# A recurrent layer on eight cores: x loaded by pairs and normalised by quarters, and the last two output products from high and low parts

## The chip, the cores and the metric

One Trainium2 chip, 8 cores. The metric is the device time in microseconds of the slowest core for one execution.

## The reference, cut to what matters

For x of 1024 rows by 512 the layer computes x + s * g, all in fp32. xn is x with each row freed of its mean and divided by its deviation.

```python
proj = xn @ in_proj_w.T                  # gate 8192 | hidden, B, C 10240 | dt 128
hBC  = silu(causal_conv4(hBC) + conv_b)  # per channel, over the rows
dt   = clip(softplus(dt + dt_bias), 0, 100)
Y    = state_space_scan(hs * dt, A = -exp(A_log), B, C) + hs * D
gg   = Y * silu(gate)                    # in 8 groups of 1024 channels
gg   = gg * rsqrt(mean(gg * gg) + 1e-5)  # the mean over a group
s    = (gg * norm_w) @ out_proj_w.T
g    = silu((silu(xn @ W_gate.T) * (xn @ W_up.T)) @ W_down.T)
out  = x + s * g
```

## The kernel before, in words

Each core computes 128 of the 1024 rows of the result. It holds a window of 1024 rows that ends with its own 128 (rows ahead of the start are zeros), so it needs nothing from other cores. The window is held transposed as `xn_hi` and `xn_lo`: a value's part that fits the fast form of fp32 matmul (`fp32r`), and the rest. A product is then three such matmuls: high by high, low by high, high by low. Weights come as a stream of tiles of 128x512, two to a DMA, into `raw`, a ring of four pairs; ScalarE copies a tile into `w_hi` (L551), GpSimd subtracts for `w_lo` (L447), both rings of 9 tiles.

**The order.** Each engine has its own queue, written by hand and run strictly in order; semaphores with constant counts connect them. TensorE runs 72 slots (8 groups of 9 tiles of channels), each with a projection over the whole window (L1165), and beside them jobs into two further banks, given by the tables in `job` (gate products, the scan's products, `turn` of the gated values, `out` products). After the slots come the last jobs, written out one by one. The convolution is on ScalarE (L616) and VectorE (L1008), the silu on ScalarE (L689) and VectorE (L1017).

**The opening.** x comes as 8 blocks of 128 rows, 256 KB each: blocks 0, 2, 4, 6 on SP's queue (`load_x`, L380) with the first pair of weights between 2 and 4, blocks 1, 3, 5, 7 on ScalarE's queue (L557). SP then waits for block 6 and issues the five small parameter loads (L397 to L402) and the weight pairs 1, 2, 3 (L391). VectorE takes statistics of blocks 0 to 3 (L795), their mean and variance (L800 to L806), GpSimd raises the variances to -0.5 (`powers`, L442), ScalarE normalises block 0 in two steps (`centre` L563, `scale` L568) and VectorE blocks 1 to 3 (L811). TensorE turns them (`turn_x`, L1138), ScalarE copies the high parts (L577), VectorE subtracts for the low ones (L818). The second half goes the same way, with block 7 on ScalarE. Between and behind them TensorE multiplies the window, half by half, with the weights of the step sizes dt and of tile 0 (`half_pass`, L1180). ScalarE splits the weight pairs 1 to 3 as they come, then copies the product of dt (L703), TensorE turns that copy (L1204), and the projections of the slots follow.

**The end.** TensorE's last jobs in order: turn of the last tile (L1320), the scan's products (`diag` L1269, `past` L1261), turn of the gated values of the last group's first half (L1274), two products of the hidden layer's output (`hidden_down`, L1306, fp32, no split), turn of the second half (L1274), five more of L1306, and the last two `out` products, h = 0 and h = 1 (L1291). All others are of split parts; these two multiply plain fp32: 4 matmuls of 128x128 by 128x512 for h = 0, and for h = 1 4 by 128x256 for each half of the columns. Their weights, `weights_out`, come in two loads of 1 MB into `cum_rows` (`last_out`), the first at tile 70 of the stream, the second (L420) when the last decays are read and SP has issued the late weights behind it. ScalarE has the squares of the gated values (`square`, L696) there: that of the first half as soon as GpSimd's `gated_y` (L476, L479) made it. VectorE overwrites `gy` for the second half (L1089, L1091), for which it waits for that square, then evacuates the turns (L970) and adds the squares up (L1024). GpSimd's pow gives the group's factor (L504). When h = 0 is done VectorE adds it (L1105), multiplies with the feed-forward part (L1108), adds x (L1112), and takes each half of h = 1 as it comes (L1117, L1120), which is stored by half.

Of the kernel before, what the change touches and what calls it, by code (L numbers as in the profile page):

```python
# [23 lines left out]
F32 = mybir.dt.float32  # L24
F32R = mybir.dt.float32r
ALU = mybir.AluOpType
# [4 lines left out]
P = 128  # L31
S, HID = 1024, 512
# [28 lines left out]
BY_ACT = (0, 7)  # L61
# [114 lines left out]
def build_program():  # L176
# [5 lines left out]
    x = dram("x", [S, HID])  # L182
# [10 lines left out]
    with ExitStack() as ctx:  # L193
# [49 lines left out]
        def whole(t):  # L243
# [4 lines left out]
        x_rows = [t[:, k * 512:(k + 1) * 512] for t in (u[0], u[1], th, whole(x_dt)) for k in range(2)]  # L248
# [7 lines left out]
        x_own = seg[0]  # L256

# [6 lines left out]
        x_in = [sem(f"x_in{k}") for k in range(ST)]  # L264
# [29 lines left out]
        ff_tanh, ht_mm, ht_set, down_mm, out_mm, end_dve, fin_act, fin_dve = (sem(n) for n in (  # L294
            "ff_tanh", "ht_mm", "ht_set", "down_mm", "out_mm", "end_dve", "fin_act", "fin_dve"))
# [81 lines left out]
        def _(sp):  # L377
            def load_x(zs):
                for z in zs:
                    sp.dma_start(x_rows[z], x[z * P:(z + 1) * P, :]).then_inc(x_in[z], 16)  # L380
# [12 lines left out]
            load_x(range(0, ST // 2, 2))  # L393
            load_weights(0)
            load_x(range(ST // 2, ST, 2))
            sp.wait_ge(x_in[ST - 2], 16)
# [25 lines left out]
            sp.dma_start(x_own[:, :], x[OWN:S, :]).then_inc(own_in, 16)  # L422
# [7 lines left out]
        def _(pool):  # L430
# [8 lines left out]
            def powers(n2):  # L439
                zs = slice(n2 * ST // 2, (n2 + 1) * ST // 2)  # L440
                pool.wait_ge(var_eps, n2 + 1)
                pool.tensor_tensor(rstd[:, zs], var[:, zs], power[:, zs], ALU.pow).then_inc(powed, 1)  # L442
# [12 lines left out]
            powers(0)  # L455
            split_lows(slot_weights(0)[:2])
            powers(1)
# [83 lines left out]
            gated_y(G - 1, 0)  # L541
            group_rstd(G - 1)

        @block.scalar
        def _(act):
# [10 lines left out]
            for z in range(1, ST, 2):  # L556
                act.dma_start(x_rows[z], x[z * P:(z + 1) * P, :]).then_inc(x_in[z], 16)  # L557

            act.wait_ge(filled, 2)
            act.activation(g_sum[:, :], power[:, 0:1], ACT.Identity).then_inc(table_set, 1)  # L560
            def centre(z):
                act.wait_ge(mean_set, 1 + z // (ST // 2))
                act.activation(x_rows[z], x_rows[z], ACT.Identity, bias=neg_mean[:, z:z + 1]).then_inc(centred, 1)  # L563

            def scale(z):
                act.wait_ge(powed, 1 + z // (ST // 2))
# [13 lines left out]
            x_high(range(ST // 2))  # L580
            split_high(first_slot[1])
            for z in BY_ACT[1:]:
                centre(z)
            for z in BY_ACT[1:]:
                scale(z)
# [112 lines left out]
            for s in range(TILES):  # L698
# [67 lines left out]
                if 1 <= s < TILES - 1:  # L766
# [12 lines left out]
                           scale=0.5).then_inc(ht_set, 1)  # L779
            weighed_high(TILES - 1)  # L780
            square(G - 1, 0)
            square(G - 1, 1)
            job_read(act, "gate", G - 1, 1)
# [4 lines left out]
        def _(dve):  # L788
# [3 lines left out]
            def statistics(zs):  # L792
                for z in zs:
                    dve.wait_ge(x_in[z], 16)
# [26 lines left out]
            statistics(range(half))  # L821
            variances(range(half))
            negate_means(range(half))
            dve.wait_ge(powed, 1)
            normalise(range(1, half))
# [7 lines left out]
            dve.wait_ge(powed, 2)  # L833
# [262 lines left out]
            sum_squares(G - 1, 1)  # L1096

# [26 lines left out]
        def _(pe):  # L1124
# [5 lines left out]
            def turn_x(zs):  # L1130

                for z in zs:
                    if z in BY_ACT:
                        pe.wait_ge(scaled, BY_ACT.index(z) + 1)
                    else:
                        pe.wait_ge(normed, z)
# [88 lines left out]
            def do_job(b, s):  # L1225
# [50 lines left out]
                if kind == "out":  # L1276
# [4 lines left out]
                    else:  # L1281
                        job_read(pe, "turn", g, h)
                        lhs = turned if h == 0 else y_diag[:, :].rearrange("p (i t) -> p i t", i=HT)
                        pe.wait_ge(last_out_in[h], 16)
                        pe.wait_ge(flip_out, TILES)
                        for n2 in range(h + 1):
# [3 lines left out]
                            for i in range(HT):  # L1290
                                last = mm(dst[:, :], lhs[:, i, :], last_out[(G - 2 + h) % 2][:, i, cols], start=(i == 0),  # L1291
                                          stop=(i == HT - 1))
# [130 lines left out]
```

## Time and profile before

| | |
|---|---|
| median of 3 runs | 739.37 us (738.98 to 739.87) |
| the profiled execution | 739.12 us, slowest core's span 737.5 us, all cores 735.9 to 737.5 us |
| TensorE matmul | 727.3 us busy (99%), 3752 matmul records |
| VectorE | 629.5 us (85%) |
| GpSimd | 564.9 us (77%) |
| ScalarE | 454.3 us (62%) |
| DMA | 76.31 MB, mean 103 GB/s |

All times of rows are microseconds from the first instruction of the slowest core (core 5), unless a row's view is of another core. PE is TensorE's matmul, PEld its weight load, DVE VectorE, ACT ScalarE, POOL GpSimd, SPq the queue of SyncE that issues DMAs. A line as L1291 is that of the kernel. "x4" counts the instructions merged in a row; the time beside it runs from the first one's start to the last one's end. A full fp32 matmul stands as two records. In brackets stands the idle time ahead and what ended it.

### The profile page before, as it was taken

To read this page: it belongs to the slowest core of one execution; us is meant where nothing else is said; L and a number is where in the kernel's file an instruction comes from. 1 tells how busy PE (TensorE), PEld (TensorE's weight loads), DVE (VectorE), ACT (ScalarE), POOL (GpSimd) and SP (SyncE) were. 2 spreads that over 40 slices of the span, in tenths; PEclk is the share of its full clock that TensorE was granted. 3 is DMA by queue.
4 is the path that set the end of the run, shared out by engine and by line. 5 is a ranking of instruction groups with operands and counts; after the bars stand their busy time and mean duration, and the time that the engine had idled before them with its cause. 6 is when DMAs were issued, how large, how long until landed. Compare 5 with 4: busy or idle time off the path is not lost.

```text
span 737.5 us, 13067 instructions; the slowest of 8 cores (735.9 to 737.5 us)
## 1 busy us (share of the span) xinstructions
PE 727.3 (99%) x3752; PEld 609.8 (83%) x3752; DVE 629.5 (85%) x712; ACT 454.3 (62%) x704; POOL 564.9 (77%) x385
## 2 busy tenths in 40 slices
PE   7999999999999999999999999999999999999998
PEld 6778788888888888888888888888888888888874
DVE  4798999888897889888898888888898888888875
ACT  3865964658546775567646676477636676567640
POOL 2767797488984899578984899668993899658980
PEclk9999999999999999999999999999999999999999
DMA  6725344022231244122230233212340232512350
GB/s 159 211 83 204 93 137 144 29 87 87 86 143 40 79 141 167 35 86 87 87 143 30 86 127 140 79 58 85 102 157 29 87 112 89 200 41 78 112 180 21
DMA packets 20949, 76.31 MB, mean 103 GB/s; under 512 B 2704, under 2 KB 3344, under 8 KB 19600
## 3 DMA queue, kind: packets, MB, share of 16 engines
q1 hardware_dynamic: 19008, 65.98, 27.0%
q10 hardware_dynamic: 1872, 9.50, 3.6%
q8 instruction: 32, 0.52, 0.3%
q14 instruction: 37, 0.30, 0.2%
HBM read 75.15 MB, written 0.33 MB: 102 GB/s over the span
## 4 chain that ended last, share of the span: by engine, by line
PE 89%; DVE 3%; DMA 3%; issue 2%; ACT 1%; POOL 1%; SPq 1%; DVEq 0%; ACTq 0%; POOLq 0%
PE proj L1165 50%; PE bank L1154 12%; PE bank L1261 10%; PE flip L1320 7%; PE bank L1269 4%; PE flip L1322 2%; DMA x_dt<-x 1%; DMA raw<-weights 1%; PE bank L1165 1%; PE proj L1306 1%; PE bank L1274 1%; DVE u L1008 1%; PE proj L1261 1%; POOL w_lo L447 1%; PE proj L1291 0%
## 5 line engine op out<-in xcount | busy, mean ns | idle before, releaser
L447 POOL TENSOR_TENSOR w_lo<-raw,w_hi 128x512 fp32r<-128x512 f32 x219 | 324.0, 1507 | 47.1 <-ACT w_hi L551 47.1
L1008 DVE SCALAR_TENSOR_TENSOR u<-proj,cv,u 128x1021 f32<-128x1021 f32 (+2 forms) x216 | 276.2, 1279 | 18.3 <-ACT u L616 2.3
L486 POOL TENSOR_TENSOR xw_lo<-xw,xw_hi 128x896 fp32r<-128x896 f32 x63 | 134.6, 2136 | 81.4 <-ACT xw_hi L682 81.4
L689 ACT ACTIVATE th<-u 128x1024 f32<-128x1024 f32 x72 | 76.3, 1060 | 135.8 <-DVE u L1008 135.7
L1165 PE MATMUL proj<-xn_hi,w_lo 128*128 128x512 f32 x568 | 155.2, 395 | 1.2 <-DVE u L1008 1.2
L1165 PE MATMUL proj<-xn_hi,w_hi 128*128 128x512 f32 x568 | 152.3, 390 | 0.0
L1165 PE MATMUL proj<-xn_lo,w_hi 128*128 128x512 f32 x568 | 152.3, 390 | 0.0
L1017 DVE SCALAR_TENSOR_TENSOR u<-th,u 128x1024 f32<-128x1024 f32 x72 | 128.9, 1790 | 8.4 <-ACT th L689 8.4
L551 ACT ACTIVATE w_hi<-raw 128x512 fp32r<-128x512 f32 x225 | 125.8, 621 | 4.0 <-DVE cum_h L929 2.2
L1165 PEld LDWEIGHTS proj<-xn_lo,w_hi 128*128 128x128 f32 x568 | 106.6, 188 | 22.7
L1165 PEld LDWEIGHTS proj<-xn_hi,w_hi 128*128 128x128 f32 x568 | 106.6, 188 | 22.5
L1165 PEld LDWEIGHTS proj<-xn_hi,w_lo 128*128 128x128 f32 x568 | 104.2, 188 | 21.9 <-issue 1.9
L908 DVE TENSOR_TENSOR xw<-flip,fac 128x896 f32<-128x896 f32 x64 | 69.5, 1086 | 32.8 <-PE flip L1320 32.5
L616 ACT ACTIVATE u<-proj,cv 128x1024 f32<-128x1024 f32 x72 | 86.5, 1201 | 5.1 <-PE flip L1320 4.4
L682 ACT ACTIVATE xw_hi<-xw 128x896 fp32r<-128x896 f32 x64 | 60.9, 952 | 36.4 <-PE bank L1261 28.6
L1320 PEld LDWEIGHTS flip<-ident,u 128*128 128x128 f32 x512 | 59.6, 140 | 8.7 <-issue 0.5
L1320 PE MATMUL flip<-ident,u 128*128 128x128 f32 x512 | 66.3, 272 | 0.0
L496 POOL TENSOR_TENSOR mix<-seg,cb 128x512 f32<-128x512 f32 x32 | 43.7, 1366 | 0.0
L668 ACT ACTIVATE seg<-cum_rows,cum_col 128x128 f32<-128x128 f32 x128 | 40.6, 389 | 0.0
L1154 PE MATMUL bank<-w_hi,xn_lo 128*128 128x512 f32 (+1 forms) x88 | 35.8, 407 | 0.3 <-POOL w_lo L447 0.3
L1154 PE MATMUL bank<-w_hi,xn_hi 128*128 128x512 f32 (+1 forms) x88 | 33.9, 385 | 0.0
L1154 PE MATMUL bank<-w_lo,xn_hi 128*128 128x512 f32 (+1 forms) x88 | 33.9, 385 | 0.0
(191 smaller groups left out, 864.4 us busy)
## 6 DMA issues: line engine op xcount, KB each, us to landing
raw<-weights SPq DMA_DIRECT2D x115, 512.0 KB, 3.4
cum_rows<-cum_heads ACTq DMA_DIRECT2D x8, 1024.0 KB, 7.8
cum_rows<-weights_out SPq DMA_DIRECT2D x2, 1024.0 KB, 8.5
u<-weights SPq DMA_DIRECT2D x2, 512.0 KB, 5.0
u<-x SPq DMA_DIRECT2D x2, 256.0 KB, 5.8
u<-x ACTq DMA_DIRECT2D x2, 256.0 KB, 6.0
th<-weights SPq DMA_DIRECT2D x1, 512.0 KB, 3.3
th<-x ACTq DMA_DIRECT2D x1, 256.0 KB, 8.8
```

What stands on the lines that cost most here:

```text
L447: pool.tensor_tensor(w_lo[:, j % RING, :], raw[:, j % (2 * RAW_PAIRS), :], w_hi[:, j % RING, :].bitcast(F32), ALU.subtract).then_inc(lo_po ...
L486: pool.tensor_tensor(xw_lo[:, :, c:c + P], xw[:, t % 2, :].rearrange("p (z c) -> p z c", c=P), xw_hi[:, :, c:c + P].bitcast(F32), ALU.subt ...
L551: act.activation(w_hi[:, j % RING, :], raw_tile(j), ACT.Copy).then_inc(hi_set, 1)
L616: act.activation(u[n % 2][:, :], proj[n % 2][:, :], ACT.Identity, bias=cv[:, 5 * n + 4:5 * n + 5], scale=cv[:, 5 * n + 3:5 * n + 4]).then_ ...
L689: act.activation(th[:, :], u[n % 2][:, :], ACT.Tanh).then_inc(tanhed, 1)
L908: dve.tensor_tensor(two_heads(xw[:, t % 2, :]), two_heads(flip[:, 0:OWN]), fac[:, 0:PRE, 2 * t:2 * t + 2].unsqueeze(3).to_broadcast([P, PR ...
L1008: dve.scalar_tensor_tensor(out=u[n % 2][:, back:S], in0=proj[n % 2][:, 0:S - back], scalar=cv[:, 5 * n + j:5 * n + j + 1], in1=u[n % 2][:, ...
L1017: dve.scalar_tensor_tensor(out=u[n % 2][:, :], in0=th[:, :], scalar=1.0, in1=u[n % 2][:, :], op0=ALU.add, op1=ALU.mult).then_inc(silued, 1)
L1154: last = mm(dst, a, b[:, 0:dst.shape[-1]], start=(i == 0 and j == 0), stop=(i == len(ws) - 1 and j == 2))
L1165: last = mm(d, a[:, k, :], v[:, k, cols], start=(j == 0 and k == 0), stop=(j == 2 and k == KT - 1))
L1261: last = mm(dst[:, :], a[:, g % 2, z, :], v[:, z, :], start=(j == 0 and z == 0), stop=(j == 2 and z == PRE - 1))
L1320: last = pe.transpose(chunk(flip, z), chunk(u[n % 2], z), ident[:, :])
```

## The change

It does two things. In the opening x lies in memory by pairs of row blocks, so that each partition reads 4 KB at once; four loads of 512 KB, all on SP's queue, replace the eight. Statistics, variances and powers are made by parts 0 to 1, 2 to 3, 4 to 7 (`X_PARTS`); block 3 is normalised on ScalarE instead of VectorE.

In the end the two last `out` products are made of three groups of `fp32r` matmuls: 12 of 512 columns for h = 0 and 24 of 256 columns for h = 1. ScalarE makes the high parts of the eight weight tiles (`end_high`, in `w_hi`), of the turned first half (`g_hi`) and second half (`y_hi`). GpSimd makes the low parts of weight tiles 0 to 5 (`end_low`) and of the first half, VectorE those of tiles 6 and 7 and of the second half. The diff, without the declarations of the semaphores and of x in memory:

```diff
@@ -58,7 +58,9 @@
-BY_ACT = (0, 7)
+X_PARTS = (range(0, 2), range(2, 4), range(4, ST))
+BY_ACT = (0, 3, 7)
+BY_DVE = (1, 2, 4, 5, 6)
 WARM = 64
@@ -245,7 +247,8 @@
-        x_rows = [t[:, k * 512:(k + 1) * 512] for t in (u[0], u[1], th, whole(x_dt)) for k in range(2)]
+        x_pairs = [u[0][:, :], u[1][:, :], th[:, :], whole(x_dt)]
+        x_rows = [t[:, k * 512:(k + 1) * 512] for t in x_pairs for k in range(2)]
         z_dt, dt, inv = (whole(t) for t in (mix[0], mix[1], skip))
@@ -254,6 +257,7 @@
         x_own = seg[0]
+        y_hi, y_lo = (t[:, 0, :].rearrange("p (i t) -> p i t", i=HT) for t in (xw_hi, xw_lo))
@@ -375,9 +381,9 @@
         def _(sp):
-            def load_x(zs):
-                for z in zs:
-                    sp.dma_start(x_rows[z], x[z * P:(z + 1) * P, :]).then_inc(x_in[z], 16)
+            def load_x(qs):
+                for q in qs:
+                    sp.dma_start(x_pairs[q].rearrange("p (a e) -> p a e", a=2), x[q]).then_inc(x_in[q], 16)
@@ -390,10 +396,10 @@
-            load_x(range(0, ST // 2, 2))
+            load_x(range(ST // 4))
             load_weights(0)
-            load_x(range(ST // 2, ST, 2))
-            sp.wait_ge(x_in[ST - 2], 16)
+            load_x(range(ST // 4, ST // 2))
+            sp.wait_ge(x_in[ST // 2 - 1], 16)
             sp.dma_start(rows[:, :, :].rearrange("p a h -> p (a h)"),
@@ -419,7 +425,7 @@
             sp.wait_ge(mixed, G * QUADS)
-            sp.dma_start(x_own[:, :], x[OWN:S, :]).then_inc(own_in, 16)
+            sp.dma_start(x_own[:, :], x[ST // 2 - 1][:, 1, :]).then_inc(own_in, 16)
             for n2 in range(2):
@@ -436,9 +442,9 @@
-            def powers(n2):
-                zs = slice(n2 * ST // 2, (n2 + 1) * ST // 2)
-                pool.wait_ge(var_eps, n2 + 1)
+            def powers(n):
+                zs = slice(X_PARTS[n].start, X_PARTS[n].stop)
+                pool.wait_ge(var_eps, n + 1)
                 pool.tensor_tensor(rstd[:, zs], var[:, zs], power[:, zs], ALU.pow).then_inc(powed, 1)
@@ -453,8 +459,9 @@
             powers(0)
+            powers(1)
             split_lows(slot_weights(0)[:2])
-            powers(1)
+            powers(2)
             split_lows(slot_weights(0)[2:])
@@ -539,7 +546,21 @@
             gated_y(G - 1, 0)
+
+            def end_low(k):
+
+                pool.wait_ge(end_hi, k + 1)
+                pool.tensor_tensor(w_lo[:, k, :], last_out[(G - 2 + k // HT) % 2][:, k % HT, :],
+                                   w_hi[:, k, :].bitcast(F32), ALU.subtract).then_inc(end_lo, 1)
+
+            for k in range(HT):
+                end_low(k)
+            pool.wait_ge(g_hi_set, 2 * G - 1)
+            pool.tensor_tensor(g_lo[:, :, :], turned[:, :, :], g_hi[:, :, :].bitcast(F32),
+                               ALU.subtract).then_inc(g_lo_set, 1)
+            end_low(HT)
             group_rstd(G - 1)
+            end_low(HT + 1)
@@ -553,17 +574,14 @@
-            for z in range(1, ST, 2):
-                act.dma_start(x_rows[z], x[z * P:(z + 1) * P, :]).then_inc(x_in[z], 16)
-
             act.wait_ge(filled, 2)
...
             def centre(z):
-                act.wait_ge(mean_set, 1 + z // (ST // 2))
+                act.wait_ge(mean_set, 1 + min(z // 2, 2))
                 act.activation(x_rows[z], x_rows[z], ACT.Identity, bias=neg_mean[:, z:z + 1]).then_inc(centred, 1)
...
             def scale(z):
-                act.wait_ge(powed, 1 + z // (ST // 2))
+                act.wait_ge(powed, 1 + min(z // 2, 2))
                 act.wait_ge(centred, BY_ACT.index(z) + 1)
@@ -577,12 +595,13 @@
-            x_high(range(ST // 2))
+            x_high(range(1))
+            centre(BY_ACT[1])
+            scale(BY_ACT[1])
+            x_high(range(1, ST // 2))
             split_high(first_slot[1])
-            for z in BY_ACT[1:]:
-                centre(z)
-            for z in BY_ACT[1:]:
-                scale(z)
+            centre(BY_ACT[2])
+            scale(BY_ACT[2])
             x_high(range(ST // 2, ST))
@@ -777,9 +796,25 @@
                            scale=0.5).then_inc(ht_set, 1)
+
+            def end_high(h):
+
+                act.wait_ge(last_out_in[h], 16)
+                for i in range(HT):
+                    act.activation(w_hi[:, HT * h + i, :], last_out[(G - 2 + h) % 2][:, i, :],
+                                   ACT.Copy).then_inc(end_hi, 1)
+
+            end_high(0)
             weighed_high(TILES - 1)
+            end_high(1)
             square(G - 1, 0)
+            job_done(act, "out", G - 2, 1)
+            job_read(act, "turn", G - 1, 0)
+            act.activation(g_hi[:, :, :], turned[:, :, :], ACT.Copy).then_inc(g_hi_set, 1)
             square(G - 1, 1)
+            job_done(act, "past", G - 1, 1)
+            job_read(act, "turn", G - 1, 1)
+            act.activation(y_hi, y_diag[:, :].rearrange("p (i t) -> p i t", i=HT), ACT.Copy).then_inc(y_hi_set, 1)
             job_read(act, "gate", G - 1, 1)
@@ -791,7 +826,7 @@
                 for z in zs:
-                    dve.wait_ge(x_in[z], 16)
+                    dve.wait_ge(x_in[z // 2], 16)
                     dve.bn_stats(st6[:, z, :], x_rows[z]).then_inc(bn, 1)
@@ -818,11 +853,14 @@
-            statistics(range(half))
-            variances(range(half))
-            negate_means(range(half))
+            for zs in X_PARTS[:2]:
+                statistics(zs)
+                variances(zs)
+                negate_means(zs)
             dve.wait_ge(powed, 1)
-            normalise(range(1, half))
+            normalise(range(1, 2))
+            dve.wait_ge(powed, 2)
+            normalise(range(2, 3))
             x_low(range(1))
@@ -830,7 +868,7 @@
             x_low(range(3, half))
-            dve.wait_ge(powed, 2)
+            dve.wait_ge(powed, 3)
             normalise(range(half, ST - 1))
@@ -1094,6 +1132,13 @@
             sum_squares(G - 1, 1)
+            dve.wait_ge(y_hi_set, 1)
+            dve.tensor_tensor(y_lo, y_diag[:, :].rearrange("p (i t) -> p i t", i=HT), y_hi.bitcast(F32),
+                              ALU.subtract).then_inc(y_lo_set, 1)
+            for k in (HT + 2, HT + 3):
+                dve.wait_ge(end_hi, k + 1)
+                dve.tensor_tensor(w_lo[:, k, :], last_out[(G - 1) % 2][:, k - HT, :], w_hi[:, k, :].bitcast(F32),
+                                  ALU.subtract).then_inc(end_lo_dve, 1)
@@ -1133,7 +1178,7 @@
                     else:
-                        pe.wait_ge(normed, z)
+                        pe.wait_ge(normed, BY_DVE.index(z) + 1)
                     for k in range(KT):
@@ -1279,17 +1324,25 @@
                     else:
-                        job_read(pe, "turn", g, h)
-                        lhs = turned if h == 0 else y_diag[:, :].rearrange("p (i t) -> p i t", i=HT)
-                        pe.wait_ge(last_out_in[h], 16)
                         pe.wait_ge(flip_out, TILES)
+                        a_hi, a_lo = (y_hi, y_lo) if h else (g_hi, g_lo)
+                        made_hi, made_lo, count = (y_hi_set, y_lo_set, 1) if h else (g_hi_set, g_lo_set, 2 * G - 1)
                         for n2 in range(h + 1):
...
                                 dst = last_out_bank(n2)
-                            for i in range(HT):
-                                last = mm(dst[:, :], lhs[:, i, :], last_out[(G - 2 + h) % 2][:, i, cols], start=(i == 0),
-                                          stop=(i == HT - 1))
+                            for j, (a, t) in enumerate(((a_hi, w_hi), (a_lo, w_hi), (a_hi, w_lo))):
+                                if j == 0:
+                                    pe.wait_ge(made_hi, count)
+                                    pe.wait_ge(end_hi, HT * (h + 1))
+                                if j == 1:
+                                    pe.wait_ge(made_lo, count)
+                                if j == 2:
+                                    pe.wait_ge(end_lo, HT + 2 * h)
+                                    passed(pe, end_lo_dve, 2 * h)
+                                for i in range(HT):
+                                    last = mm(dst[:, :], a[:, i, :], t[:, HT * h + i, cols], start=(j == 0 and i == 0),
+                                              stop=(j == 2 and i == HT - 1))
                             last.then_inc(out_mm if h else done[b], 1)
@@ -1412,7 +1465,7 @@
         on[:, PRE - c:] = 1.0
-        cores.append({"x": window, "chunk_on": on, **shared})
+        cores.append({"x": np.ascontiguousarray(window.reshape(ST // 2, 2, P, HID).transpose(0, 2, 1, 3)), "chunk_on": on, **shared})
     return cores
```

## Rows read from the trace of the kernel before

**Rows 1.** The page, its head: span and cores.
```profile
span 737.5 us, 13067 instructions; the slowest of 8 cores (735.9 to 737.5 us)
```

**Rows 2.** The chain that ended last, 0 to 40 us: start, us, what.
```profile
3.08 10.04 DMA x_dt<-x
...
15.92 9.73 DMA raw<-weights
...
27.60 1.01 ACT ff_h L703
...
28.75 1.06 PE flip L1204 x8
```

**Rows 3.** The timeline, 8 to 28 us: start, us, engine, line, operation.
```profile
8.23 1.29 DVE L795 BATCH_NORM_STATS2 st<-u 128x6 f32<-128x512 f32 x2 [0.72 <-DMA u<-x]
...
12.27 1.94 PE L1138 MATMUL proj<-ident,u 128*128 128x128 f32 x16 [1.55 <-ACT u L568]
...
27.14 1.07 PE L1180 MATMUL proj<-xn_hi,w_hi 128*128 128x512 f32 x4
```

**Rows 4.** The DMA view, 2 to 12.8 us, then 19 to 26 us.
```profile
DMA packets 1296, 2.62 MB, mean 243 GB/s; under 512 B 144, under 2 KB 144, under 8 KB 1296
...
DMA packets 824, 1.99 MB, mean 285 GB/s; under 512 B 348, under 2 KB 352, under 8 KB 822
```

**Rows 5.** The timeline of the end, all engines, in order of time.
```profile
712.24 0.38 SPq L420 DMA_DIRECT2D cum_rows<-weights_out  x1
...
713.16 0.95 ACT L682 ACTIVATE xw_hi<-xw 128x896 fp32r<-128x896 f32 x1 [3.72 <-DVE xw L908]
...
718.13 0.64 ACT L696 ACTIVATE squares<-gy 128x512 f32<-128x512 f32 x1 [4.02 <-POOL gy L479]
...
720.85 0.69 DVE L1089 TENSOR_TENSOR gy<-proj,y_diag 128x512 f32<-128x512 f32 x1 [0.27 <-PE bank L1274]
...
721.30 1.02 PE L1306 MATMUL proj<-u,ff_h 128*128 128x512 f32 x2
...
722.49 0.63 PE L1274 MATMUL bank<-ident,gy 128*128 128x128 f32 x4 [0.16 <-DVE gy L1091]
...
727.24 3.60 PE L1291 MATMUL proj<-cum_rows,turned 128*128 128x512 f32 x8
...
730.68 1.89 PE L1291 MATMUL proj<-cum_rows,y_diag 128*128 128x256 f32 x8
...
731.03 0.75 DVE L1105 SCALAR_TENSOR_TENSOR acc<-proj,g_rstd,acc 128x512 f32<-128x512 f32 x1 [2.13 <-PE proj L1291]
...
734.41 0.48 DVE L1117 SCALAR_TENSOR_TENSOR part<-flip,g_rstd,ff_h 128x256 f32<-128x256 f32 x1
```

**Rows 6.** The DMA view from 708 us: core 5, then core 0 (last: us to landing).
```profile
cum_rows<-weights_out SPq DMA_DIRECT2D x1, 1024.0 KB, 8.2
...
cum_rows<-weights_out SPq DMA_DIRECT2D x1, 1024.0 KB, 5.5
```

**Rows 7.** The timeline, 24 to 47 us: series of equal instructions (x is their count).
```profile
24.22 5.18 POOL L447 TENSOR_TENSOR w_lo<-raw,w_hi 128x512 fp32r<-128x512 f32 x4 [4.54 <-ACT w_hi L551]
...
30.58 0.40 PE L1154 MATMUL bank<-w_hi,xn_lo 128*128 128x512 f32 x1
...
33.31 1.07 PE L1165 MATMUL proj<-xn_hi,w_lo 128*128 128x512 f32 x4
...
44.59 2.71 ACT L551 ACTIVATE w_hi<-raw 128x512 fp32r<-128x512 f32 x5
```

**Rows 8.** The timeline of PE at 42 us: matmuls of 132 columns.
```profile
41.99 0.61 PE L1165 MATMUL bank<-xn_lo,w_hi 128*128 128x132 f32 x4
42.44 0.61 PE L1165 MATMUL bank<-xn_hi,w_hi 128*128 128x132 f32 x4
```

**Rows 9.** Busy time by stretch: PE (x), PEld (x), DVE, ACT, POOL, PEclk, DMA, GB/s.
```profile
1.90:5.20 3.30, 3.29 (x16) 3.30 (x17) 0.00 (x0) 1.49 (x2) 0.00 (x0) 1.00 0.78 189
5.40:10.40 5.00, 5.00 (x48) 5.00 (x47) 3.10 (x10) 0.15 (x1) 0.17 (x1) 1.00 1.00 283
```

More of the change, by code:

```diff
@@ L180, in dram @@
         return nc.dram_tensor(name, shape, dt, kind=kind).ap()
-    x = dram("x", [S, HID])
+    x = dram("x", [ST // 2, P, 2, HID])
     weights = dram("weights", [PAIRS, P, 2, 512])
@@ L261, in build_program @@
         bank += [proj[1][:, 0:512], proj[1][:, 512:S]]
-        x_in = [sem(f"x_in{k}") for k in range(ST)]
+        x_in = [sem(f"x_in{k}") for k in range(ST // 2)]
         w_in = [sem(f"w_in{r}") for r in range(RAW_PAIRS)]
@@ L292, in build_program @@
                 "g_lo_set", "acc_set"))
-        ff_tanh, ht_mm, ht_set, down_mm, out_mm, end_dve, fin_act, fin_dve = (sem(n) for n in (
-            "ff_tanh", "ht_mm", "ht_set", "down_mm", "out_mm", "end_dve", "fin_act", "fin_dve"))
+        ff_tanh, ht_mm, ht_set, down_mm, out_mm, end_dve, fin_act, fin_dve, end_hi, end_lo, \
+            end_lo_dve, y_hi_set, y_lo_set = (sem(n) for n in (
+            "ff_tanh", "ht_mm", "ht_set", "down_mm", "out_mm", "end_dve", "fin_act", "fin_dve",
+            "end_hi", "end_lo", "end_lo_dve", "y_hi_set", "y_lo_set"))
         def passed(eng, s, count):
```

## The prediction

> **What bounds the kernel now.** I first read the head of the page and the times. The slowest core spans 737.5 us [rows 1]; that execution took 739.12 us and the median of the runs is 739.37 us. So 1.6 us lie outside the span and the profiled execution stands 0.25 us under the median. Sums are made against the profiled execution and 0.25 us is added at the end. A difference of 0.2% (1.5 us) is about what a measurement of this kernel can tell from none.
>
> Then the chain of waits, because the change touches only the first 28 us and the last 30 us. The middle is one stream of matmuls on TensorE, so whatever the front gives is a shift of all that follows. In the front the chain is not arithmetic. SP waits until the last part of x has landed, 10.04 us after its issue at 3.08. Only then does it issue the parameters and the weight pairs 1 to 3, and a pair issued at 15.92 lands 9.73 us later. ScalarE splits these weights in order, copies the product of the step sizes at 27.60, and TensorE turns it at 28.75 [rows 2]. TensorE's own work ahead of that turn runs out at about 28.05, since four matmuls start at 27.14 with a pace of about 0.227 us [rows 3]; it waits some 0.7 us for that copy.
>
> In the end there are two limits that meet. The next-to-last output product starts at 727.24 and the last one at 730.68 [rows 5]: four full fp32 matmuls each, every one shown as two records. When the next-to-last is done, VectorE starts at 731.03 a series of dependent steps that reaches the second half of the last product at 734.41, 3.38 us later without a gap over 0.2 us; the last product is itself done just before 734.41 [rows 5].
>
> **The change, part by part.**
>
> *x by pairs.* Eight loads of 256 KB on two queues become four of 512 KB on SP, with 4 KB per descriptor instead of 2 KB. The bytes are the same. Between 2 and 12.8 us x and the first weight pair flow at 243 GB/s; between 19 and 26 us one queue alone, mostly with 4 KB packets, reaches 285 GB/s [rows 4]. 2.62 MB take 10.8 us at the first rate and 9.2 us at the second: at best 1.6 us earlier. Against that stands the start, with few requests under way, and that nothing is left on the second queue: I allow 0.5 us later as the other end. I take 0.5 us earlier, nearer to the rate of before because it is the same stretch of the kernel, in which all cores load at once. Since SP's wait for the last part heads the chain, that shift passes to the parameters, the weights, the copy at 27.60 and the turn at 28.75 one for one.
>
> *x by quarters.* Two more small chains of statistics on VectorE, two pow in place of one on GpSimd ahead of the second half, and row block 3 is centred and scaled on ScalarE in place of VectorE. Now the statistics of blocks 2 and 3 start at 8.23, after 0.72 us of waiting for them, and take 1.29 us [rows 3]: blocks 0 and 1 have theirs at 7.5 and are held up until 9.5. So the first turn, now at 12.27 [rows 3], can come at most 2 us earlier; I take 1.5 us, as VectorE does the other two blocks' statistics in between. If VectorE carries this through to the second half of the window, TensorE comes to the turn of the step sizes at about 26.6 in place of 28.05. But it was not TensorE that was late there; its wait grows from 0.7 us to some 1.7 us. I cost this part at nothing: the landing of the weights hides it. If the loads came more than 1.5 us earlier, TensorE would be late next. Front in sum: -0.5 us (from -1.6 to +0.5).
>
> *The added splits of the end, on ScalarE.* Four copies of the first half of the output weights stand after the last hidden copy, while ScalarE is idle for 3.72 us until 713.16 [rows 5]; five such copies take 2.71 us [rows 7], so four take 2.2 us: hidden. The next four wait for the second load of output weights. That is issued at 712.24 [rows 5] and lands 8.2 us later on the slowest core [rows 6], at 720.4. At the pace of 0.54 us of those five they end near 720.4 + 0.1 + 2.2 = 722.7. Queued behind them is the square of the group's first half, which ran at 718.13 for 0.64 us [rows 5] and now ends at 723.2 (ScalarE's starts overlap a little). VectorE's step at 720.85, which overwrites what the square reads [rows 5], waits for it and moves to about 723.3, by 2.45 us. Two steps later comes TensorE's turn of the last half, at 722.49 [rows 5], now 724.95. TensorE has only two full fp32 matmuls in hand between the two turns; the last of them starts at 721.30 and with 0.86 us each [rows 5] they are done at 722.2. It stands still 2.8 us in place of 0.3 us. The five products of the hidden layer behind the turn, and all after them, move by 2.45 us.
>
> *The products themselves.* Four fp32 matmuls (3.44 us, 727.24 to 730.68) become twelve of high and low parts. Twelve of these took 2.73 us, from 30.58 to 33.31 [rows 7]. That gives 0.71 us back. The last product becomes 24 matmuls of 256 columns. The trace has none: with 132 columns the pace is 0.45 us for four, 0.11 us each [rows 8], with 512 it is 0.227 us [rows 7]. So 2.7 to 5.4 us in place of 3.44 us. In between I take 0.12 us, because 512 columns are paced by their columns and half of 0.227 is 0.11, the floor that 132 columns show: 2.9 us.
>
> *Operands in time?* Moved by 2.45 us the next-to-last product starts at 729.7 and the last at 732.4. GpSimd is free just before 718.13, for its last step is what the square there waited for [rows 5], and needs 1.3 us for a low part (four in 5.18 us [rows 7]): four are done at 723.2. ScalarE's high part of the turned half follows VectorE's evacuation and ends near 726.1; then GpSimd makes its low part until 727.5, the fifth low weight until 728.8, the pow, and the sixth until 730.7. It is wanted at 732.4 + 8 x 0.12 = 733.4. VectorE's low part and two low weights end near 730.4. All hidden, the tightest by 2.7 us.
>
> *Sum of the end.* The next-to-last product ends 2.45 - 0.71 = 1.75 us later, and the 3.38 us of VectorE's series behind it are untouched, so the end moves by +1.75 us. TensorE's last product would allow 735.4 + 0.1, against the 736.15 at which VectorE comes to it, so it is not the limit.
>
> Together: 739.12 - 0.5 + 1.75 = 740.4 us, with 0.25 us for the median 740.6 us.
>
> **Clock.** The gap of 2.8 us is longer than any that TensorE has now. At the start of the kernel 16 turns took the 3.3 us up to 5.2, while 48 took the 5.0 us from 5.4 [rows 9], a pace half as fast, although the column of the granted clock reads 1.00 in both. By the Trainium skill ("TensorE: Matmul & The Clock Gate", Why this matters for your kernels) longer idle gaps between bursts of matmuls bring TensorE back to half its clock. The sum goes without it; it is a rival below.
>
> **The rivals.**
> A. *The square does not wait* (12%). On core 0 the same load took 5.5 us, 2.7 us less than on core 5 [rows 6]; there the 2.45 us would be gone. If the load is that quick on all cores, the end gives -0.71 us and the front -0.5 us: 738.2 us. Against it: the slowest core is the one with the slow load, and it decides the time.
> B. *The quarters count* (13%). If the loads come some 1.5 us earlier, the front gives 1.5 us: 739.6 us. For it the 285 GB/s of [rows 4]; against it that these were reached later.
> C. *The clock falls in the gap* (7%), and the time ends slower than before beyond doubt. It decides only if the gap stays near 2.8 us. The price by the start: 3.3 us of work at half pace lose 1.7 us [rows 9], all of it ahead of the next-to-last product: 742.3 us.
> D. *The 256-column matmuls run at the pace of 512* (5%): the last product takes 5.4 us and ends at 737.9 in place of 735.4, 1.8 us behind VectorE's arrival: 742.4 us.
> E. *One queue is slower than two* (6%): x lands 0.5 us later, 741.6 us.
> That the change doesn't do what it says is out: both places are on the chain.
>
> **How the numbers follow.** The forecast, a stall of 2.45 us and a small gain in front, has 57%, at 740.6 us and from 739.6 to 741.6 us by itself. Faster by over 0.2% (under 737.9 us) needs A together with a good front: 7%. Slower by over 0.2% (over 740.85 us) are C, D, E and the upper part of the forecast, 24 of its 57: 42%. The rest, 51%, is within 0.2%. The range reaches from just short of A's forecast, 738.3 us, to C and D, 742.3 us.
>
> **What would show it.** In the changed profile: ScalarE waits for the load of output weights until about 720 and squares near 722.6; VectorE's step of 720.85 comes near 723; TensorE's last turn has an idle time of 2.5 to 3 us ahead; the next-to-last product has 12 records in 2.7 us and the last 24 in 2.9 us; the turn of the step sizes starts half a microsecond earlier, near 28.2, and TensorE waits longer for it. The prediction is wrong if the square keeps its place, if the front moves by over 1.5 us, or if the last product is paced above 0.14 us a matmul.

## The result, and the profile after the change

The kernel became slower: 742.93 us, the median of four runs (742.28 to 744.44), beside 739.29 us for the kernel before (738.98 to 739.87). The ratio is 1.0051, with a 95% interval from 1.0039 to 1.0064. The forecast of 740.6 us was too low, and 742.93 us lies 0.6 us above the upper end of its range. Here and below a ratio compares only the executions in the usual, fast state, while a median is over all executions, also those in which one die ran at a lower clock and was up to 15% slower, so the two can differ by a tenth of a per cent.

The execution with a profile took 744.44 us, the slowest of the four. First stands the head of its page, to be held against [rows 1].

```profile
span 742.9 us, 13143 instructions; the slowest of 8 cores (737.8 to 742.9 us)
```

The list of cores follows (the span, then the mean granted clock). Core 1 is far behind the rest (core 4, not shown, is next with 741.2 us); in two of the other three runs the slowest core had 740.7 or 740.8 us, as core 2 here.

```profile
core 1: 742.9 us, clock 0.992
core 2: 740.7 us, clock 0.995
...
core 5: 739.1 us, clock 0.998
```

**The end.** The chain of waits of core 1, from 712 us on, in order of time: start, us, what.

```profile
711.96 9.25 DMA cum_rows<-weights_out
...
721.82 1.65 ACT w_hi L804 x3
723.48 0.53 ACT squares L715
...
724.17 0.70 DVE gy L1127
...
725.80 1.09 PE bank L1319 x4
726.89 6.74 PE proj L1359 x10
733.62 2.74 PE proj L1344 x12
```

Before, the chain of this stretch ran over TensorE; now it starts with a DMA. The load lands, ScalarE makes its four high parts, and only then the square. VectorE's step (L1127, before at 720.85 [rows 5]) and TensorE's turn follow. The ten records of the hidden products after the turn take 6.74 us. The timelines of the same core, engine by engine:

```profile
721.28 2.19 ACT L804 ACTIVATE w_hi<-cum_rows 128x512 fp32r<-128x512 f32 x4 [7.46 <-DMA cum_rows<-weights_out]
723.38 0.61 ACT L715 ACTIVATE squares<-gy 128x512 f32<-128x512 f32 x1
...
718.42 0.68 DVE L1115 TENSOR_TENSOR y_off<-proj,skip 128x512 f32<-128x512 f32 x1
719.02 1.73 DVE L1117 TENSOR_TENSOR y_diag<-gate,e_cum 128x512 f32<-128x512 f32 x1
720.67 1.75 DVE L1120 TENSOR_TENSOR y_off<-y_off,gate 128x512 f32<-128x512 f32 x1
724.17 0.69 DVE L1127 TENSOR_TENSOR gy<-proj,y_diag 128x512 f32<-128x512 f32 x1 [1.74 <-ACT squares L715]
...
717.66 5.89 POOL L553 TENSOR_TENSOR w_lo<-cum_rows,w_hi 128x512 fp32r<-128x512 f32 x4
...
725.80 1.09 PE L1319 MATMUL bank<-ident,gy 128*128 128x128 f32 x4 [3.74 <-DVE gy L1129]
...
736.19 0.64 PE L1344 MATMUL proj<-w_hi,xw_hi 128*128 128x256 f32 x4
736.66 0.64 PE L1344 MATMUL proj<-w_hi,xw_lo 128*128 128x256 f32 x4
```

Three things are to be seen. The square moved from 718.13 [rows 5] to 723.38. Two products of VectorE that read and write SBUF alone took 1.73 and 1.75 us beside GpSimd's four low parts, while L1115, which also reads PSUM, took 0.68 us beside the same series. And TensorE stood still for 3.74 us. Before, the same two products took 0.68 us each (core 5):

```profile
719.30 0.68 DVE L1079 TENSOR_TENSOR y_diag<-gate,e_cum 128x512 f32<-128x512 f32 x1
719.90 0.68 DVE L1082 TENSOR_TENSOR y_off<-y_off,gate 128x512 f32<-128x512 f32 x1
```

On core 5 of after the square was done by 721.9, and the wait is there all the same, because of the second thing:

```profile
719.53 1.73 DVE L1117 TENSOR_TENSOR y_diag<-gate,e_cum 128x512 f32<-128x512 f32 x1
721.18 1.76 DVE L1120 TENSOR_TENSOR y_off<-y_off,gate 128x512 f32<-128x512 f32 x1
723.04 0.69 DVE L1127 TENSOR_TENSOR gy<-proj,y_diag 128x512 f32<-128x512 f32 x1
...
724.76 0.63 PE L1319 MATMUL bank<-ident,gy 128*128 128x128 f32 x4 [2.20 <-DVE gy L1129]
```

The busy time by stretch of core 1 (columns as in [rows 9]) shows one more effect. Behind the gap the granted clock is 0.50, the lower of the two levels, 1.2 GHz; later it is 2.4 GHz again.

```profile
726.00:731.70 5.70, 5.70 (x10) 2.71 (x10) 5.13 (x10) 1.85 (x3) 4.09 (x4) 0.50 0.01 4
731.80:738.90 7.10, 7.10 (x40) 5.67 (x39) 4.22 (x6) 0.60 (x1) 0.91 (x1) 1.00 0.00 0
```

Cores 0, 2, 3, 4 and 6 show the same fall for a shorter stretch of 3 to 3.5 us, cores 5 and 7 none. Before, no core shows it there.

**The front.** TensorE on core 1:

```profile
10.25 1.07 PE L1183 MATMUL proj<-ident,u 128*128 128x128 f32 x8
12.77 1.06 PE L1183 MATMUL proj<-ident,u 128*128 128x128 f32 x8 [1.45 <-DVE u L846]
14.72 1.91 PE L1225 MATMUL proj<-xn_hi,w_lo 128*128 128x512 f32 x4 [0.89 <-ACT xn_hi L595]
16.43 1.91 PE L1225 MATMUL proj<-xn_hi,w_hi 128*128 128x512 f32 x4
...
28.54 1.04 PE L1249 MATMUL flip<-ident,ff_h 128*128 128x128 f32 x8
```

The first turn is earlier than the 12.27 of [rows 3], but the first product comes 4.47 us behind it, where on core 5 of before it was 2.93 us (12.27 to 15.20) and on the other cores 2.90 to 2.94 us. Its first eight matmuls go at 0.43 us each instead of 0.23 us: the clock fell here too, on cores 1, 2, 4 and 5. In the chain of waits of the opening the parameters and weights no longer stand; it now goes from the first blocks of x and the second statistics over GpSimd's pow and ScalarE's block 3 to TensorE:

```profile
10.17 0.94 POOL rstd L448
...
11.44 0.72 ACT u L581
...
14.72 6.42 PE proj L1225 x20
```

**The sum on an ordinary core.** Core 2 of after (span 740.7 us) against core 5 of before (737.5 us): the last turn moved from 722.49 to 724.75 us, +2.26; from there to the end of the span it is 16.0 us instead of 15.0 us. Cores 5 and 7, whose clock did not fall behind the gap, need 14.3 us (739.1 less 724.76) and 14.4 us. So the products gave 0.65 us back and the clock took 1.6 us: 2.26 - 0.65 + 1.6 = 3.2 us.

### The profile page after: what moved, and what is told of

It reads as the page before. It is cut to its first block, busy times and chain, and to the rows that moved or that the text cites. A ratio compares the mean times of both kernels' runs of the same rounds, so it can differ in the third digit from the quotient of the medians.

```text
span 742.9 us, 13143 instructions; the slowest of 8 cores (737.8 to 742.9 us)
## 1 busy us (share of the span) xinstructions
PE 729.4 (98%) x3764; PEld 613.0 (83%) x3764; DVE 636.3 (86%) x716; ACT 460.8 (62%) x716; POOL 576.1 (78%) x393
## 4 chain that ended last, share of the span: by engine, by line
PE 87%; DVE 4%; issue 3%; ACT 2%; DMA 2%; POOL 1%; SPq 0%; DVEq 0%; ACTq 0%; POOLq 0%
PE proj L1210 48%; PE bank L1199 11%; PE bank L1306 10%; PE flip L1373 7%; PE bank L1314 3%; PE proj L1225 2%; PE flip L1375 2%; PE proj L1359 1%; DVE u L1046 1%; DMA cum_rows<-weights_out 1%; PE bank L1210 1%; PE bank L1319 1%; DMA u<-x 1%; ACT w_hi L572 1%; POOL w_lo L453 1%
## 5 line engine op out<-in xcount | busy, mean ns | idle before, releaser
L1046 DVE SCALAR_TENSOR_TENSOR u<-proj,cv,u 128x1021 f32<-128x1021 f32 (+2 forms) x216 | 276.2, 1279 | 18.5 <-ACT u L635 2.2
```

The costliest lines, as they stand in the source:

```text
L1046: dve.scalar_tensor_tensor(out=u[n % 2][:, back:S], in0=proj[n % 2][:, 0:S - back], scalar=cv[:, 5 * n + j:5 * n + j + 1], in1=u[n % 2][:, ...
```

## The experiments

The kernel before ran again beside each of three groups of experiments: its medians were 739.89 us (e1 to e4), 739.22 us (e5 to e9) and 739.84 us (e10 to e12). Ratios are to it.

**e1: only the front; e2: only the end.** Each has one half of the diff, told apart by these lines, e1 first:

```
-    x = dram("x", [S, HID])
+    x = dram("x", [ST // 2, P, 2, HID])
...
+BY_ACT = (0, 3, 7)
```
```
+            for k in range(HT):
+                end_low(k)
...
+            end_high(0)
             weighed_high(TILES - 1)
+            end_high(1)
```

> Only the front of the change: x by pairs and quarters, block 3 on ScalarE; the end is that of before. By the prediction 0.5 us faster (738.8 us). By the theory from the profile after, in which the turns of x cannot start before the 64 warming turns are over and block 3 waits on ScalarE behind the first high part, the second half of the window comes 0 to 1.5 us later: 739.3 to 740.8 us, with TensorE no longer waiting for the copy of the step sizes by over 0.5 us.

> Only the end of the change: the front is that of before. If the loss is all of the end, this stands at 742 to 743 us, with an idle time of 3 to 3.8 us ahead of TensorE's last turn of gated values and a granted clock of 0.5 for a stretch behind it. If the front bears half of it, 741 us.

e1: 739.55 us, 0.9998 [0.9988, 1.0007]. e2: 742.06 us, 1.0034 [1.0021, 1.0047]. The loss is the end's, and the front is worth nothing that can be measured. The profile of e1 shows what stands against its gain, on core 7: TensorE waits for block 3 from ScalarE, and the clock is at 0.60 on the mean of the next 3.5 us (timeline, then busy time by stretch).

```profile
13.51 0.63 PE L1143 MATMUL proj<-ident,u 128*128 128x128 f32 x4 [1.00 <-ACT u L569]
14.98 1.40 PE L1185 MATMUL proj<-xn_hi,w_lo 128*128 128x512 f32 x4 [0.84 <-ACT xn_hi L578]
```
```profile
15.00:18.50 3.50, 3.50 (x10) 2.78 (x11) 2.90 (x11) 1.27 (x3) 2.30 (x2) 0.60 0.83 226
```

First turn to first product was 4.33 us on all eight cores, 2.9 us before, and the clock fell on five of them. In e2 TensorE waited 2.74 us on the slowest core, VectorE's two products took 1.74 and 1.76 us, and the clock fell on four cores (0, 3, 5 and 7). It stayed at 1.00 on the other four, although core 2 had the longest gap of all, 2.80 us, and core 6 one of 2.41 us.

**e3: the square ahead of the four high parts.**

```
-            end_high(1)
             square(G - 1, 0)
+            end_high(1)
```

> The change with one exchange on ScalarE: the square of the last group's first half ahead of the four high parts that wait for the second load of output weights. If ScalarE's queue alone makes the gap, VectorE's overwriting step starts near 720.3 again and the time falls by 3 us or more, to 739.5 us or under. If GpSimd's low parts beside VectorE's two products (0.69 us each before, 1.73 and 1.75 us after) are a second limit, VectorE's step starts near 722.4, the gap is about 2 us, the clock holds, and the time is 740.3 to 741.3 us.

742.06 us, 1.0029 [1.0017, 1.0041]. The square is back at 717.95, and yet more than half of the loss stays. Core 1, VectorE and then TensorE:

```profile
720.77 1.75 DVE L1120 TENSOR_TENSOR y_off<-y_off,gate 128x512 f32<-128x512 f32 x1
722.63 0.69 DVE L1127 TENSOR_TENSOR gy<-proj,y_diag 128x512 f32<-128x512 f32 x1
...
724.35 0.63 PE L1319 MATMUL bank<-ident,gy 128*128 128x128 f32 x4 [2.19 <-DVE gy L1129]
```
```profile
725.60:728.80 3.20, 3.20 (x5) 1.35 (x4) 2.85 (x5) 1.11 (x2) 2.94 (x2) 0.50 0.03 8
```

VectorE comes to L1127 straight from its stretched products, with no wait between. The wait for the square had hidden a second limit. The clock fell behind this shorter gap as well, on six cores; on cores 3 and 5 it stayed at 1.00 behind gaps of 2.21 and 2.19 us.

**e4: the square first, and GpSimd's low parts late.** One low part before the gated product of GpSimd, the others only when VectorE has made the last half:

```
-            gated_y(G - 1, 0)
...
-            for k in range(HT):
-                end_low(k)
+            end_low(0)
+            gated_y(G - 1, 0)
+            pool.wait_ge(gy_set, 2 * G)
+            end_low(1)
...
+            end_low(2)
+            end_low(3)
             end_low(HT)
```

> As the exchange, and GpSimd makes one low part ahead of its gated product and the next ones only once VectorE has written the last gated values. Both limits are off: VectorE's two products take 0.69 us again, TensorE's last turn stands 0.2 to 0.5 us behind its two full products, the clock stays, and the time is that of the front alone less 0.7 us (738.6 to 740 us). If only the queue mattered this is the same as the exchange alone.

739.53 us, 0.9998 [0.9989, 1.0006]. Core 3:

```profile
719.56 0.68 DVE L1120 TENSOR_TENSOR y_diag<-gate,e_cum 128x512 f32<-128x512 f32 x1
...
722.76 0.63 PE L1322 MATMUL bank<-ident,gy 128*128 128x128 f32 x4 [0.16 <-DVE gy L1132]
...
731.64 0.74 DVE L1153 SCALAR_TENSOR_TENSOR acc<-proj,g_rstd,acc 128x512 f32<-128x512 f32 x1
...
732.51 0.71 PE L1347 MATMUL proj<-w_lo,xw_hi 128*128 128x256 f32 x4 [1.15 <-POOL w_lo L552]
```

Both stalls are gone (the second product of VectorE is at 0.68 us too), and the clock does not fall behind the turn on any core. A new wait of 1.15 us stands in the last product, for the low weight that GpSimd makes last. The saved 0.7 us of the next-to-last product doesn't show either: VectorE comes to its series (L1153) 8.88 us behind the turn, later than the 8.54 us of before (722.49 to 731.03 [rows 5]). Ahead of that series its own low parts of two weight tiles, made beside GpSimd's, took 2.38 us.

**e5: only the low parts late, the square still behind the load.** The order of ScalarE is that of after, and all four low parts stand behind the added wait:

```
+            pool.wait_ge(gy_set, 2 * G)
             for k in range(HT):
                 end_low(k)
```

> The change with GpSimd's first four low parts only once VectorE has written the last gated values; the square still stands behind the four high parts on ScalarE. If the two limits are independent, VectorE's products take 0.69 us again but its overwriting step still waits for the square (to near 723 on cores whose load lands at 720 or later), the gap stays 2.5 to 3.5 us there, and the time stays at 741.5 to 742.9 us. If the contention alone made the loss, 740 us or under.

743.43 us, 1.0052 [1.0039, 1.0066]. Core 3:

```profile
719.84 0.69 DVE L1121 TENSOR_TENSOR y_off<-y_off,gate 128x512 f32<-128x512 f32 x1
722.75 0.69 DVE L1128 TENSOR_TENSOR gy<-proj,y_diag 128x512 f32<-128x512 f32 x1 [2.22 <-ACT squares L716]
```

VectorE is quick again and waits 2.22 us for the square instead; TensorE's gap is 2.12 us, and the clock falls behind it. It is like that on cores 1, 3, 4 and 6. On the other four, where the load landed early, the gap is only 0.65 to 1.06 us and the clock stays. The edit also has a price of its own: with the low parts late, TensorE waits 0.97 us for the last low weight in the last product. On core 3 that moves VectorE's last step by some 0.3 us (3.51 us from the start of its series, 3.25 us on core 1 of after).

With e3 and e4 this shows two limits on one step, either of them enough for more than half of the loss. In ratios, after stood at 1.0051. Removing one limit brings 0.0022, or 1.6 us (e3), or nothing (e5, with its own 0.3 us in it); removing both brings 0.0053, or 3.9 us (e4). With the square first, taking GpSimd's low parts away brings 2.5 us (e3 to e4, 742.06 to 739.53).

**e7: the gap filled.** Sixteen matmuls of 512 columns into a free bank stand in front of the last turn. They are not part of the computation.

```
             hidden_down(DOWN[1])
+            pe.wait_ge(flip_out, TILES)
+            for _ in range(16):
+                mm(halves(flip, 0), xn_hi[:, 0, OWN:S], xn_hi[:, 1, 0:512], start=True, stop=True)
             do_job(*WHEN[("turn", G - 1, 1)])
```

> The change with 16 matmuls of 128x512 more (3.6 us, result unused) on TensorE in the gap, ahead of its last turn of gated values. The gap itself stays, so by queue and contention alone the time stays at 742.9 us or grows by up to 0.5 us. If the fallen clock behind the gap costs 1.7 us or more, it goes, and the time is 740.7 to 741.5 us with a granted clock of 1.0 up to the end.

741.78 us, 1.0032 [1.002, 1.0044]. Core 1:

```profile
721.96 4.24 PE L1410 MATMUL flip<-xn_hi 128*128 128x512 f32 x16
726.04 0.60 PE L1319 MATMUL bank<-ident,gy 128*128 128x128 f32 x4
```
```profile
726.50:731.50 5.00, 5.00 (x16) 2.49 (x15) 4.34 (x7) 1.17 (x3) 2.99 (x4) 1.00 0.00 0
```

The last turn comes later than in after (726.04 against 725.80), and still the kernel is faster (1.0032 against 1.0051, though the intervals overlap a little): from the turn to the end of the span (740.4) it is 14.4 us, with the clock at 1.00, where core 1 of after needs 17.1 us and core 2 16.0 us. On all eight cores the clock stays at 1.00 behind the filled gap. So it was the idle time that let the clock fall, and its price is the 1.6 us read above.

**e8: the front with block 3 back on VectorE.**

```
-BY_ACT = (0, 3, 7)
-BY_DVE = (1, 2, 4, 5, 6)
+BY_ACT = (0, 7)
+BY_DVE = (1, 2, 3, 4, 5, 6)
```

> The front of the change alone, with block 3 back on VectorE; loads by pairs and statistics by quarters stay. If block 3 on ScalarE, behind the first high part, is what ate the gain of the quarters, the way from the first turn of x to the first product falls from 4.33 us to 3.0 to 3.4 us, the clock holds in the opening, and the time is 738.5 to 739.2 us against 739.5 us of the front as it was changed. If not, it stays at 739.5 us.

738.67 us, 0.9992 [0.9983, 1.0001]. The clock stays at 1.00 in the opening on every core (the row is that of core 1), and on four of them first turn to first product is 2.9 to 3.0 us again; on the other four it is 3.3 to 4.3 us, with a pause of TensorE between the turns. In times, e1 and e8 are not told apart: their intervals overlap.

```profile
15.00:18.50 3.50, 3.50 (x15) 2.60 (x16) 3.07 (x12) 0.59 (x2) 1.59 (x2) 1.00 0.88 130
```

**e9: of the end only the next-to-last product.** The front is that of before. The square stands first and the low parts late as in e4; the second load isn't split, and the last product is the full fp32 one of before. Against e4, the lines of the end that matter:

```
-            end_low(HT)
             group_rstd(G - 1)
-            end_low(HT + 1)
...
             square(G - 1, 0)
-            end_high(1)
```

> The front of before, and of the end only the next-to-last output product in parts, its low weights and the square placed so that nothing waits; the last product stays fp32. VectorE's series behind the next-to-last product set the end before, so 0.7 us less on it should be 0.7 us less of time: 738.6 us, if no other wait takes its place. If the last product had been the limit, no gain (739.3 us).

738.70 us, 0.9989 [0.9981, 0.9998]. On core 0 the last turn is at 722.25 and VectorE's series starts at 730.10: 7.85 us, where before it was 8.54. That is the 0.7 us of the product, undisturbed.

**e10: the front of e8 with the end of e9. e11: only the loads of x by pairs. e12: e10 with 48 warming turns in place of 64.** Of e11 the lines that matter, then of e12:

```
-            for z in range(1, ST, 2):
-                act.dma_start(x_rows[z], x[z * P:(z + 1) * P, :]).then_inc(x_in[z], 16)
...
-                    dve.wait_ge(x_in[z], 16)
+                    dve.wait_ge(x_in[z // 2], 16)
```
```
-WARM = 64
+WARM = 48
```

> The front with block 3 on VectorE and the end with only the next-to-last product in parts, square and low parts placed so that nothing waits. Each alone stood at 0.9992 and 0.9989 of before; if front and end add up, 0.9981, 737.9 us against 739.3 us. If they share one limit, no better than the better of the two, 738.5 us.

> Only the four loads by pairs; statistics, powers and normalising by halves as before, and the end of before. By the prediction the loads are what sets the opening and bring 0.5 us (738.8 us). By the theory that the copy of the step sizes waited for the weight pairs behind x, and these now land over 1 us earlier, 0.5 to 1 us (738.3 to 738.8 us). If TensorE's own way was as long as the loads' all along, no change (739.3 us).

> The repaired kernel with 48 warming turns in place of 64. If the warming turns are what holds the first turn of x at 10.5 to 11.7 us, it starts about 1.7 us earlier on the cores whose first block is normalised by then (near 9 us), and the time falls by up to 0.5 us more; if the gap opened by it lets the clock fall, the first product slows down and the time rises by 0.5 to 1.5 us.

e10: 738.27 us, 0.9978 [0.9969, 0.9988], the lowest of the study and ahead of both kernels; e8 and e9 multiplied give 0.9981. In its profile the clock fell in the opening on one core, 3, the slowest (0.50 from 15.5 to 18.5 us, behind a pause of 1.44 us between two turns), so block 3 on VectorE doesn't exclude this fall, though e1 had it on five cores. e11: 738.87 us, 0.9982 [0.9966, 0.9998], which can't be told from e10; the pairs alone may be all of the front's worth. e12: 739.88 us, 1.0002 [0.9993, 1.0012], 1.6 us slower than e10. Its slowest core, 6, has its first turn at 9.81 and the turn of the step sizes only at 29.86:

```profile
9.81 0.63 PE L1170 MATMUL proj<-ident,u 128*128 128x128 f32 x4 [0.53 <-ACT u L587]
...
13.25 1.94 PE L1170 MATMUL proj<-ident,u 128*128 128x128 f32 x8 [1.45 <-DVE u L840]
16.03 2.04 PE L1212 MATMUL proj<-xn_hi,w_lo 128*128 128x512 f32 x4 [0.84 <-ACT xn_hi L596]
```
```profile
12.60:18.50 5.90, 4.41 (x14) 3.58 (x15) 5.67 (x15) 1.75 (x4) 1.56 (x3) 0.51 0.36 77
```

The turn is earlier, the pauses between the turns come into the open, and the clock is at 0.51 through them. It fell so in the opening on five cores, where in e10 it fell on one.

## Why the prediction was wrong, step by step

The step that failed is the clock. The sum put it at nothing and left it to a rival of 7%; the runs show 1.6 us for it on an ordinary core and 2.8 us on core 1. A second step failed beside it, the front, of which 0.5 us was taken and nothing came. With these two sizes the sum is 740.6 + 1.6 + 0.5 = 742.7 us, beside 742.93 us measured. A third, "All hidden", had the mechanism of the stall incomplete, and it was luck that this hardly changed its size.

- **The queue on ScalarE**: right as a mechanism. The square stood behind the second load and moved to 723.38 (722.6 was worked out for its start, 723.2 for its end), VectorE's step to 724.17 and the last turn to 725.80 on the slowest core, where 723.3 and 724.95 were said. The gap was 3.74 us there and 2.2 to 2.4 us on cores 5 and 2; 2.8 us was forecast. What goes beyond 2.2 us is the load's, which landed at 721.2 on core 1. On four of the eight cores (0, 3, 5 and 7) the gap was 2.19 to 2.21 us, and VectorE came to its step without waiting for the square: there the second limit, below, set it.
- **"All hidden"**, the step on the operands: this one failed. It asked only when GpSimd would be done, and not what it does to VectorE meanwhile. The low parts stretched L1117 and L1120 from 0.68 to 1.73 and 1.75 us, some 2.1 us on the very step that waited for the square. Since the two lie side by side they do not add up, but it made rival A void: on core 5, whose load was quick, the gap was there all the same. That this second limit alone gives nearly the gap of the first is chance, and the forecast of 2.45 us, measured as 2.26 us, owes its fit to it. The Trainium skill ("SBUF — State Buffer", SBUF: two separate sides) has VectorE and GpSimd share a pair of ports as an exclusive lock, for an operation of VectorE with two SBUF inputs against one of GpSimd that reads SBUF. The trace agrees on which operations suffer: 1.73 us with both inputs in SBUF, 0.68 us with one in PSUM. That it is a lock and not a share, these rows don't show. The profile of before could have warned of it. Its equal products L1017, VectorE's u from th and u, both in SBUF, took from 1.2 to 2.9 us between 60 and 200 us, a spread that the row alone doesn't tie to GpSimd:

```profile
L1017 DVE SCALAR_TENSOR_TENSOR u<-th,u x15: 1207/1595/2907, 64.6 to 194.8; 128x1024 f32<-128x1024 f32 x15
```

- **The clock** (rival C, 7%): its chance was far too low. The price of 1.7 us was right, 1.6 us measured; it "decides only if the gap stays near 2.8 us" was wrong, since 2.19 us were enough in e3 and 2.80 us were not on core 2 of e2. It came on six of eight cores, and on core 1 in a longer stretch, which makes 17.1 us from the turn to the end in place of 14.3: 2.8 us. Together with the stall it is what carries the time out of the forecast, 2.26 - 0.65 + 1.6 beside 2.45 - 0.71.
- **The products**: right. 0.71 us was said for the next-to-last, 0.65 to 0.7 us measured. Matmuls of 256 columns are paced at 0.12 us (736.19 to 736.66 for four), the value taken; rival D is out.
- **x by pairs**: 0.5 us was taken, from -1.6 to +0.5. e11 has 0.9982, 1.3 us, with an interval from 0.1 to 2.5 us. Rival E (one queue slower) is out. The way that was argued is not confirmed: SP passes its wait for x, and issues the parameters, at 12.76 us on the mean of the eight cores of e11 and at 12.95 us before, 0.2 us earlier, in the one profile of each. Where the rest of e11's gain comes from stays open. Nor does such a shift pass on "one for one" everywhere: of before, core 5 alone waited ahead of the turn of the step sizes; on the other seven the turn stood at 26.81 to 27.88 and followed TensorE's own work.
- **x by quarters**, costed at nothing: failed as an argument, its size open. TensorE's first turn was taken 1.5 us earlier and its arrival at the turn of the step sizes at 26.6. The first turn did come at 10.25 on core 1, but at 11.6 to 11.8 on cores 0, 3 and 6, where the warming turns were still running, and on core 1 the turn of the step sizes was at 28.54. Block 3 on ScalarE stretched the way from first turn to first product from 2.93 to over 4.3 us, and the clock fell on four cores. So the loads are no longer the limit, and TensorE is: the copy before that turn now waits 0.44 us for the product, not for weights. The front came out at 0.9998 (e1), the pairs alone at 0.9982 (e11), so this part probably gave the pairs' gain back; the two intervals overlap, and that is not shown.

**The sum.** Front and end apart are 0.9998 and 1.0034, the whole 1.0051 [1.0039, 1.0064]. The rest, 0.0019 or 1.4 us, lies within what the intervals allow. Whether the two halves also disturb each other stays open: of after there are only four runs, and they were not made beside e1 and e2.

## What to carry to other kernels

Work put on an idle engine is not free by being idle: ask what it is queued ahead of, and whether it shares SBUF with a neighbour that is on the path. Look for a second limit under a wait before repairing the first; only both repairs together took the loss away here. A stall on TensorE costs its length and can cost nearly as much again in clock, as on six of eight cores here, so 0.7 us of saved matmuls is no reason to risk 2 us of idle time.

## What the runs showed of the hardware

- GpSimd and VectorE slowed each other. GpSimd's four low parts took 5.89 us beside VectorE's products, 5.18 us in [rows 7], and one alone 1.28 us (e4); VectorE's products of 0.68 us took 1.73 to 1.76 us, and an update of an accumulator in SBUF 1.58 us when low parts ran beside it (e4, e10).
- The length of a gap of TensorE did not decide whether the clock fell. It went to 0.50 behind gaps of 2.12 us (e5, core 3) to 3.74 us (after, core 1), but not behind 2.20 us on core 5 of after, nor behind 2.80 us on core 2 of e2. In the opening it stayed at 1.00 with a wait of 1.55 us before the first turn [rows 3], and fell with 1.45 and 0.89 us (after, core 1) and in e12. What decides between such cases these runs don't show.
- Sixteen warming turns fewer made a kernel 1.6 us slower (e12 against e10). They compute nothing; without them the clock fell to 0.50 in the opening on five cores in place of one.
